# Embedding centred by an added matmul, finer alternation of two kinds of products, and added matmuls before the tail

### What does this kernel compute?

```python
# x 5120x64, adj 5120x5120, first 2048 rows "users", the others "items", all float32
u = par_u[0] * par_u[1] * (diag_u[:, None] * x[:nu] @ W_u) + x[:nu]
i = par_i[0] * par_i[1] * (diag_i[:, None] * x[nu:] @ W_i) + x[nu:]
e = concatenate([u, i])
h = adj @ (adj.T @ e)
out = (h - mean(h)) * rsqrt(var(h) + 1e-5) * ln_gamma + ln_beta + x
result = layernorm(x + out)       # rows of 64, eps 1e-5
```

### Which lines change?

The four steps of VectorE and the one of GpSimd per batch of e become two of VectorE: the weights are centred once (the mean over their columns is taken off), and the term x is centred by a second matmul for each panel pair, of the turned x with the constant I - 1/64, into PSUM banks of its own. c2 holds that constant for two panels. The weights are loaded before the constants; the vectors and the diagonal are spread before the second batch of x is turned. Blocks from the fourth on run in four alternations of four slots; the third block's first four slots follow straight on the second block's last, and y of the fourth block is turned later. Seven matmuls with an unused result stand before the last groups of the normalisation.

```diff
-        gamma_ps = bank[5][:, 264:265]
-        zeros_ps = bank[5][:, 0:P]
+        xc_ps = [bank[5], bank[7]]
+        diag_ps = bank[7][:, 272:272 + NT]
+        vec_ps = bank[7][:, 128:128 + 2 * D + 4]
+        gamma_ps = bank[7][:, 264:265]
+        zeros_ps = bank[7][:, 0:P]
+        spare_ps = bank[5][:, 256:256 + P]
...
+        def w_block(h):
+
+            return w2[h * D:(h + 1) * D, :].rearrange("p (g c) -> p g c", g=2)[:, :, h * D:(h + 1) * D]
+
...
         def _(pool):
-            for k in range(NBATCH):
-
-                pool.wait_ge(e_summed, k + 1)
-                e_k = by_panel(e_all[:, k * BATCH * D:(k + 1) * BATCH * D])
-                nc.gpsimd.tensor_tensor(e_k, e_k, on_rows(e_sum[k % 2]), ALU.add).then_inc(e_ready, 1)
+
+            nc.gpsimd.memset(c2, 0.0).then_inc(c2_zeroed, 1)
+            pool.wait_ge(c2_zeroed, 1)
+            pool.wait_ge(const_in, 16)
+            for h in range(2):
+                at = slice(h * D, (h + 1) * D)
+                nc.gpsimd.tensor_copy(c2[at, at], fold_sb[at, :]).then_inc(c2_ready, 1)
...
+            for h in range(2):
+                act.dma_start(w_block(h),
+                              weights.rearrange("(g d) c -> d g c", g=2)).then_inc(w_in, 16)
             act.dma_start(const_sb, constants).then_inc(const_in, 16)
-            for h in range(2):
-                act.dma_start(w2[h * D:(h + 1) * D, :].rearrange("p (g c) -> p g c", g=2)[:, :, h * D:(h + 1) * D],
-                              weights.rearrange("(g d) c -> d g c", g=2)).then_inc(w_in, 16)
...
+            dve.wait_ge(w_in, 32)
+            for h in range(2):
+                at = slice(h * D, (h + 1) * D)
+                nc.vector.tensor_reduce(w_mean[at, :], w_block(h), AXIS.X, ALU.add).then_inc(w_summed, 1)
+            dve.wait_ge(w_summed, 2)
+            nc.vector.tensor_scalar(w_mean, w_mean, -1.0 / D, None, ALU.mult).then_inc(w_meant, 1)
+            dve.wait_ge(w_meant, 1)
+            for h in range(2):
+                mean = w_mean[h * D:(h + 1) * D, :].rearrange("p (g d) -> p g d", d=1).to_broadcast([D, 2, D])
+                nc.vector.tensor_tensor(w_block(h), w_block(h), mean, ALU.add).then_inc(w_ready, 1)
+
             dve.wait_ge(vec_spread, 1)
+            dve.wait_ge(diag_t, 1)
             nc.vector.tensor_copy(vec_sb[:, :], vec_ps).then_inc(vec_ready, 1)
             dve.wait_ge(vec_ready, 1)
             nc.vector.tensor_tensor(par_prod, par[:, 0:4:2], par[:, 1:4:2], ALU.mult).then_inc(scale_ready, 1)
             nc.vector.tensor_copy(gamma_col[:, :], gamma_ps).then_inc(gamma_ready, 1)
-            dve.wait_ge(diag_t, 1)
             dve.wait_ge(scale_ready, 1)
...
             for k in range(NBATCH):
                 dve.wait_ge(xw_ready, k + 1)
-                nc.vector.tensor_tensor(by_panel(e_tmp[k % 2]), by_panel(xw_ps[k % 2][:, :]),
+                e_k = e_all[:, k * BATCH * D:(k + 1) * BATCH * D]
+                nc.vector.tensor_tensor(by_panel(e_k), by_panel(xw_ps[k % 2][:, :]),
                                         on_rows(row_scale[:, k * BATCH:(k + 1) * BATCH]), ALU.mult).then_inc(e_scaled, 1)
                 dve.wait_ge(e_scaled, k + 1)
-                dve.wait_ge(x_in[k], 16)
-                e_k = e_all[:, k * BATCH * D:(k + 1) * BATCH * D]
-                nc.vector.tensor_tensor(e_k, e_tmp[k % 2], x_batch(k), ALU.add).then_inc(e_added, 1)
-                dve.wait_ge(e_added, k + 1)
-                if k >= 2:
-                    dve.wait_ge(e_ready, k - 1)
-                nc.vector.tensor_reduce(e_sum[k % 2], by_panel(e_k), AXIS.X, ALU.add).then_inc(e_reduced, 1)
-                dve.wait_ge(e_reduced, k + 1)
-                nc.vector.tensor_scalar(e_sum[k % 2], e_sum[k % 2], -1.0 / D, None, ALU.mult).then_inc(e_summed, 1)
+                nc.vector.tensor_tensor(e_k, e_k, xc_ps[k % 2][:, :], ALU.add).then_inc(e_ready, 1)
...
             y_after = {R: 0, FIRST[1] + R: 1, FIRST[2]: 2}
-            for b in range(3, LAST):
+            for b in range(4, LAST):
                 y_after[FIRST[b - 1] + SA[b - 1] + R] = b
 
             y_after[FIRST[LAST] + 1] = LAST
+            y_after[FIRST[3]] = 3
             for b in range(NB):
                 for k in range(2 * SA[b]):
                     if FIRST[b] + k in y_after:
                         turn_y(y_after[FIRST[b] + k])
                     turn(b, k)
-                    if 3 <= b < 3 + NBATCH and k == SA[b] + R:
+                    if 3 <= b < 3 + NBATCH and k == SA[b] + 4:
                         mean_c(b - 3)
...
             def embed(k):
                 pe.wait_ge(xt_ready, k + 1)
                 if k >= 2:
-                    pe.wait_ge(e_scaled, k - 1)
+                    pe.wait_ge(e_ready, k - 1)
+                if k == 1:
+
+                    pe.wait_ge(scale_ready, 2)
                 g = 0 if k * BATCH < NU else 1
                 for j in range(BATCH // 2):
-                    mm = pe.matmul(xw_ps[k % 2][:, j * P:(j + 1) * P], xt_sb[k % 2][:, j * P:(j + 1) * P],
-                                   w2[:, g * P:(g + 1) * P], start=True, stop=True)
+                    at = slice(j * P, (j + 1) * P)
+                    pe.matmul(xw_ps[k % 2][:, at], xt_sb[k % 2][:, at], w2[:, g * P:(g + 1) * P], start=True, stop=True)
+                    mm = pe.matmul(xc_ps[k % 2][:, at], xt_sb[k % 2][:, at], c2, start=True, stop=True)
                 mm.then_inc(xw_ready, 1)
...
-            def product(b, k):
-
+            def product(b, k0, k1):
+
+                for k in range(k0, k1):
+                    multiply_slot(b, k)
+
+            def multiply_slot(b, k):
                 n = FIRST[b] + k
...
-            def chunk(b, c):
-                for k in range(SA[b] * c, SA[b] * (c + 1)):
-                    product(b, k)
-                    if b == LAST and c == 1 and k == SA[b] + 4:
-                        turn_h(0)
-                        turn_h(1)
-                    if b == LAST and c == 1 and k == SA[b] + 5:
-                        sum_squares(0)
-                        sum_squares(1)
-
 
             pe.wait_ge(zeros_made, 1)
             for i in range(8):
@@ -722,41 +735,68 @@
 
             pe.wait_ge(const_in, 16)
             turn_x(0)
-            turn_x(1)
-            pe.wait_ge(w_in, 32)
-            pe.wait_ge(w_zeroed, 1)
-            embed(0)
             spread_vec()
             turn_diag()
+            turn_x(1)
+            pe.wait_ge(w_ready, 2)
+            pe.wait_ge(w_zeroed, 1)
+            pe.wait_ge(c2_ready, 2)
+            embed(0)
+            embed(1)
             turn_x(2)
-            embed(1)
+            behind(0, 0)
+            embed(2)
             turn_x(3)
-            embed(2)
+            behind(0, 1)
+            embed(3)
             turn_x(4)
-            embed(3)
-            behind(0, 0, 1)
+            behind(0, 2, 3)
             embed(4)
-            behind(0, 2, 3, 4, 5, 6, 7, 8, 9)
+            behind(0, 4, 5, 6, 7, 8, 9)
 
 
             behind(1, 0, 1)
-            chunk(0, 0)
+            product(0, 0, 4)
             behind(1, 2, 3, 4)
-            chunk(0, 1)
+            product(0, 4, 8)
             behind(1, 5, 6, 7, 8, 9)
             behind(2, 0, 1)
-            chunk(1, 0)
+            product(1, 0, 4)
             behind(2, 2, 3, 4, 5, 6, 7, 8, 9)
-            chunk(1, 1)
-            behind(3, 0, 1)
-            for b in range(2, NB):
-                chunk(b, 0)
-                if b + 1 < NB:
-                    behind(b + 1, *range(2 if b == 2 else 5, 10))
-                chunk(b, 1)
-                if b + 2 < NB:
-                    behind(b + 2, 0, 1, 2, 3, 4)
-
+            product(1, 4, 8)
+            product(2, 0, 4)
+            behind(3, 0, 1, 2)
+            product(2, 4, 8)
+            behind(3, 3, 4, 5, 6)
+            product(2, 8, 12)
+            behind(3, 7, 8, 9)
+            product(2, 12, 16)
+            behind(4, 0, 1, 2, 3, 4)
+            for b in range(3, LAST):
+                product(b, 0, 4)
+                behind(b + 1, 5, 6)
+                product(b, 4, 8)
+                behind(b + 1, 7, 8, 9)
+                product(b, 8, 12)
+                if b < PREV:
+                    behind(b + 2, 0, 1)
+                product(b, 12, 16)
+                if b < PREV:
+                    behind(b + 2, 2, 3, 4)
+
+            product(LAST, 0, 13)
+            turn_h(0)
+            turn_h(1)
+            product(LAST, 13, 14)
+            sum_squares(0)
+            sum_squares(1)
+            product(LAST, 14, 16)
+
+
+            pe.wait_ge(sd_ready, 1)
+            for i in range(7):
+                mm = pe.matmul(spare_ps, e_all[:, 0:P], e_all[:, P:2 * P], start=True, stop=True)
+            mm.then_inc(warmed, 1)
             for k in range(2, 4):
                 turn_h(k)
```

More of the change, by code:

```diff
@@ L79, in gnn_layer @@
         eps = stat[:, 2:3]
-        e_sum = [stat[:, 8:16], stat[:, 16:24]]
+        w_mean = stat[:, 8:10]
         c_sum = stat[:, 24:24 + NT]
```

(16 more changed lines are left out.)

### Where does the old version spend its time?

One profiled execution on the slowest core, in us unless ns is written; L12 is line 12 of the kernel. 1 busy time (PEld: TensorE's weight loads), 2 busy tenths in 40 slices (PEclk: granted clock), 3 DMA queues, 4 the chain that ended last, 5 costly groups with the idle time before them and its releaser, 6 DMA issues.

```text
span 412.5 us, 15127 instructions
## 1 busy us (share of the span) xinstructions
PE 389.0 (94%) x7046; PEld 260.3 (63%) x7046; DVE 265.5 (64%) x258; ACT 107.8 (26%) x267; POOL 92.3 (22%) x105
## 2 busy tenths in 40 slices
PE   7969999979999999999999999999999999999981
PEld 6856766555666656665666666556566656666771
DVE  2996750591376484948558493946749483999555
ACT  2112220701340161143016113401611340153232
POOL 0310030203058303204030411403041130303232
PEclk9998999998999999999999999999999999999975
DMA  8999999999267959795886979598697969000003
GB/s 251 348 349 362 385 386 386 386 384 387 104 224 289 310 207 378 246 388 195 327 305 214 377 244 387 174 349 287 229 331 252 390 227 336 2 4 5 2 27 102
DMA packets 61300, 108.63 MB, mean 263 GB/s; under 512 B 2219, under 2 KB 15148, under 8 KB 61238
## 3 DMA queue, kind: packets, MB, share of 16 engines
q1 hardware_dynamic: 60784, 107.49, 73.2%
q10 hardware_dynamic: 454, 0.19, 0.2%
HBM read 106.35 MB, written 1.31 MB: 261 GB/s over the span
## 4 chain that ended last, share of the span: by engine, by line
PE 82%; DVE 10%; issue 2%; ACT 2%; DMA 1%; POOL 0%; ACTq 0%; DVEq 0%
PE psum L638 40%; PE psum L677 39%; DVE turned L489 5%; ACT y_rep L371 2%; PE psum L691 2%; PE psum L699 1%; DMA ring<-in_weights_dram 1%; DVE e_all L467 1%; DVE stat L471 1%; DVE ring L462 1%; DVE stat L520 0%; DVE h_sums L574 0%; POOL h_sums L313 0%; DVE x_all L563 0%; DVE y_rep L554 0%
## 5 line engine op out<-in xcount | busy, mean ns | idle before, releaser
L489 DVE STREAM_TRANSPOSE turned<-ring 128x1280 f32<-128x1280 f32 x136 | 192.6, 1477 | 63.2 <-PE psum L677 63.1
L638 PE MATMUL psum<-ring,e_all 128*64 128x256 f32 (+1 forms) x1760 | 180.0, 363 | 1.4 <-POOL e_all L288 0.6
L677 PE MATMUL psum<-turned,y_rep 32*64 32x320 f32 x4352 | 160.3, 434 | 8.1 <-issue 4.7
L638 PEld LDWEIGHTS psum<-ring,e_all 128*64 128x64 f32 x1760 | 120.6, 138 | 61.7 <-issue 12.5
L677 PEld LDWEIGHTS psum<-turned,y_rep 32*64 32x64 f32 x4352 | 99.3, 133 | 65.2 <-issue 16.8
L313 POOL TENSOR_TENSOR h_sums<-h_new,h_sums 128x320 f32<-128x320 f32 x76 | 63.6, 870 | 280.6 <-ACT h_new L384 280.6
L371 ACT COPY y_rep<-y_own 32x256 f32<-32x256 f32 (+1 forms) x160 | 62.7, 392 | 94.8 <-DVE y_own L499 92.9
L384 ACT COPY h_new<-psum 128x320 f32<-128x320 f32 x76 | 30.5, 428 | 166.8 <-PE psum L677 146.7
L499 DVE STREAM_TRANSPOSE y_own<-psum 128x256 f32<-128x256 f32 (+1 forms) x11 | 4.6, 418 | 61.3 <-PE psum L638 61.3
L489 DVE STREAM_TRANSPOSE ring<-ring 128x1280 f32<-128x1280 f32 x24 | 33.7, 1473 | 0.3
L677 PE MATMUL psum<-ring,y_rep 32*64 32x320 f32 x768 | 26.6, 429 | 0.0
(11 more groups left out here) (52 smaller groups left out, 77.4 us busy)
## 6 DMA issues: line engine op xcount, KB each, us to landing
ring<-in_adj_dram SPq DMA_DIRECT2D x90, 1024.0 KB, 11.3
ring<-in_adj_dram SPq DMA_DIRECT2D x20, 512.0 KB, 9.2
x_all<-in_x_dram SPq DMA_DIRECT2D x5, 256.0 KB, 6.1
out_dram<-x_all SPq DMA_DIRECT2D x2, 384.0 KB, 2.5
out_dram<-x_all SPq DMA_DIRECT2D x2, 256.0 KB, 2.4
ring<-in_constants_dram ACTq DMA_DIRECT2D x1, 96.0 KB, 3.2
ring<-in_weights_dram ACTq DMA_DIRECT2D x2, 32.0 KB, 4.4
ring<-in_diags_dram ACTq DMA_DIRECT2D x1, 20.0 KB
```

The lines of the kernel that those rows point to most:

```text
L489: nc.vector.transpose(slot(n).rearrange("p (m t i) -> p t m i", i=Q, m=GA), of.rearrange("p t (m j) -> p t m j", j=Q)).then_inc(t_ready, 1)
L638: mm = pe.matmul(y_ps(b)[D * c:D * (c + 1), 0:cols], e_all[:, t * D:(t + 1) * D], panels(b)[:, t, cols * c:cols * (c + 1)], start=(t == 0) ...
L677: mm = pe.matmul(h_ps(b, chunk)[g][D * h:D * (h + 1), 0:PW], y_rep[b % 2][rows, m * D:(m + 1) * D], by_half[rows, i, h], start=(m == 0), s ...
```

### How long did it take before?

| what | before |
|---|---|
| median of 3 runs (lowest, highest) | 414.15 us (411.35, 415.26) |
| profiled execution, its span | 414.31 us, 412.5 us |
| TensorE matmul busy | 389.0 us, 94% |
| VectorE, ScalarE, GpSimd busy | 265.5, 107.8, 92.3 us |
| TensorE matmuls busy, 20 to 30 us | 7.14 of 10 us |
| TensorE idle before the first product | 2.89 us |
| granted TensorE clock 33 to 35 us | 0.51 |
| granted TensorE clock 397 to 404 us | 0.50 |
| VectorE's steps for one batch of e (third batch) | 0.69, 1.05, 0.70, 0.04 us |
| product run of 8 slots, most, and the one at 145 us | 8.80, 9.25 us |
| product run of 4 slots at 40 us | 4.49 us |
| multiply, five loads of 512 columns | 8.78 us |
| last four groups of matmuls, 395.78 to 403.63 us | 2.07, 2.35, 1.92, 1.51 us |

### What was predicted before the run?

The prediction took TensorE as the bound (389.0 us busy of a 412.5 us span). It summed +0.7 +4.0 +0.4 -2.7 = +2.4 us, so 416.5 us, and gave 416.0 us as likeliest, range 410.0 to 420.0.

### Faster or slower?

Change in run time: +1.5%.

The changed kernel takes 419.18 us (median of 4 runs, 417.58 to 419.46), the kernel before 412.75 us beside it; the ratio is 1.0146, with a 95% interval of 1.0097 to 1.0194. It is slower by about 1.5%. The profiled spans are 412.5 and 417.3 us: 4.8 us more. The gap between 6.4 and 4.8 us is the kernel before's profiled execution, which took 414.31 us, 1.6 us above its median.

A forecast was written before the change was run, and what follows sets the result against it.

The forecast's parts named there:

- The start's cost: Embedding before the first product: 20 more matmuls make that product start 1 to 2 us later, partly returned by less half clock; +0.7 us.
- the tail's gain: Last four groups of the normalisation: added matmuls fill a 1.84 us idle and keep full clock, 7.85 us to about 5; -2.7 us.
- the third block's cost: Between second and third blocks' products: TensorE waits for ScalarE without two loads' matmuls, +3.5 us plus lower clock; +4.0 us.
- the alternation: Long product runs split into four-slot runs: hidden VectorE delays give -2 us, sixteen more switches cost +2.4 us; +0.4 us.
- what the forecast hoped for: At the first product: a shorter idle may return part of the 1.8 us that half clock cost it (6.26 against 4.49).
- perhaps half a microsecond of lower clock: Third block's first product: a possible clock loss after TensorE's wait, about half a microsecond on top of +3.5 us.
- the five delays by VectorE's mean: Five long product runs held 0.45 us each for VectorE's mean (9.25 against 8.80 us); four-slot runs hide it, -2 us.

### Why the time came out inside the forecast range, and not for the sizes that were given

The forecast was 416.0 us in a range of 410 to 420, as a sum of +2.4 us. Measured were 419.18 us, 6.4 us over the kernel before in the medians and 4.8 us in the profiled spans: inside the range, near its upper end, and 1.5% slower, an outcome that had been given a chance of 0.27 against 0.55 for a change within 1%. The sum had four terms. The start's cost was forecast 5.7 us too small and the tail's gain 2.1 us too large; the third block's cost was forecast 1.7 us too large, and the alternation, forecast as a small cost, was a gain, 3.8 us better. That the total came out within range is in good part luck, since these misses cancel down to 2.4 us.

**The main causes of the slowdown** are two, and each is shown by undoing it in the changed kernel. With the whole start put back the kernel took 409.48 us, 9.7 us less than the changed kernel; with only the two loads' matmuls put back between the second and third blocks' products it took 412.47 us, 6.7 us less, level with the kernel before (ratio 1.0007, 0.9974 to 1.0040). With both put back it took 407.89 us, 1.1% under the kernel before: what is left of the change, the finer alternation and the tail's matmuls together, is a gain. The 9.7 and 6.7 us can't be added: both together gave 11.3 us. In the profiled executions each of the two holds 1.7 us from the tail, where the changed kernel met half clock and these runs did not, though neither edit touches the tail; the start itself is 7.2 us and the third block 6.1 us by the traces.

**The start, forecast at +0.7 us, cost 5.8 us at the first product (31.1 to 36.9 us) and 6.4 us at the end of the second block.** That TensorE would pace the embedding in place of VectorE was right: VectorE waits 2 to 3 us for it at each of the last three batches. Without the 20 matmuls that centre x the first product started 6.4 us sooner and the time was 410.86 us. That is not all the matmuls' doing. In that execution the embedding also began 1.2 us sooner; from its begin to the last batch it took 13.2 us in place of 18.4, so the matmuls are worth 5.2 us there. With the constants loaded first in both kernels they are worth 4.4 us (13.2 against 17.6). The forecast had 5.3 us for them (its own price of 1.16 us for four gives 5.8), which is near enough.

The step that was mis-sized is the begin. The forecast had the last batch ready at 24.8 us and named no later begin and no half clock for the embedding. The batch was ready at 29.2 us, 4.4 us later, and 3.8 of these are the begin: the embedding started at 10.84 us and not at 7.08. It also ran its first ten matmuls at a granted clock of 0.50, up to about 15 us (a matmul each 0.43 us against 0.22). The constants, loaded after the weights, came in at 7.75 us, and TensorE stood for 2.96 us. It would be wrong to lay the late begin on the order of the loads alone: with the constants loaded first again the time was 418.04 us and the embedding began at 10.25 us. TensorE's program order has the vectors and the diagonal ahead of the second turn of x, and it then waited for those loads, 1.19 and 1.20 us. VectorE had the centred weights ready at 8.1 us in that trace, so about 2 us of the late begin (an estimate from 10.25 and 8.1 us) come from what stands ahead of the embedding in TensorE's order. Keeping the matmuls but putting the vectors and the diagonal behind the first embedding was not tried. The late begin costs only together with the added matmuls: without them an embedding that began at 9.61 us still gave the first product at 30.5 us, since VectorE's work on a batch had fallen from 2.6 to 1.4 us (the forecast had it 0.9 us less).

The clock did give back what the forecast hoped for: after a shorter idle (1.97 against 2.89 us) the first product took 4.57 us and not 6.26. But from there to the end of the second block the changed kernel took 41.2 us against 38.9, with a pause of 1.09 us in the middle of a product at 48.8 us (the trace with the two loads put back has the same), so that the 1.7 us were lost again. Why was not found.

**The third block, forecast at +4.0 us, cost +2.3 us net.** The mechanism was as forecast. ScalarE copies y (6.6 us) before it moves the second block's last sums, so the product may not start; TensorE idles 3.26 us where two loads' matmuls stood. What was given as "perhaps half a microsecond of lower clock" was 2.7 us: the next 120 records took 8.02 us, and 5.34 with the two loads put back. The pause and the clock make 6.0 us, and the stretch fell by 6.1 us (43.7 to 37.6) in that run. The net is smaller than this, since something else in the same stretch gains: with the two loads in place it took 37.6 us against 41.4 in the kernel before. There a pause of 1.90 us inside a product, at 90.60 us, was followed by a granted clock of 0.70 from 94 to 98 us, in the next loads' matmuls. Whether the finer alternation, the later turn of y for the fourth block or chance took this pause away, no run shows.

The Trainium skill, "TensorE: Matmul & The Clock Gate", section "HAM oscillation — how this bites in real kernels", tells of waits between bursts of matmuls after which the clock is throttled, so that a wait costs more than its length. The traces agree: the wait of 3.3 us before the third block's product slowed the records behind it in all five traces that have it (6.77, 6.81 and 8.02 us for the next 120, 8.53 and 9.05 us for all 128), against 5.34 and 5.62 us for the 120 in the two that filled it with matmuls.

**The alternation, forecast at +0.4 us, gained 3.4 us** (267.9 to 264.5 us from the third block's end to the normalisation, and 264.5 to 265.5 in all the runs that keep it). The step that failed was the count of what the long runs lost. Only the five delays by VectorE's mean were priced (0.45 us each, 2 us). Of the 13 product runs of 256 records in this stretch ten took longer than the 8.80 us of the others, by 7.8 us together; 5.7 us of that went in five runs that lost 1.0 to 1.4 us each (9.86 us at 126.44 us), with a pause in mid-run that the chain can only call issue (0.32 us there). None of these is in the chain of the changed kernel in this stretch. The price of a further alternation was put at 0.15 us and was 0.33 us (a block at 35.8 us against a floor of 35.2 us with two fewer): the forecast had only the products' half of it, and splitting the loads' matmuls costs as much again. The 13 further alternations cost 4.4 us in this stretch, and 7.8 less 4.4 is the 3.4 us. Why the pauses in mid-run vanish with shorter runs was not found. That the gain is the alternation's is read from the traces, and from a single one of the kernel before, in an execution 1.6 us above that kernel's median; no run had the alternation undone alone.

**The tail, forecast at -2.7 us, gave -0.6 us.** The added matmuls did as forecast for what follows them: four groups in 4.63 us against 7.85. From the last product's end to the end of the span it was 16.2 us against 18.5, so 2.3 us of those 3.2 reached the end. But in this profiled execution the last two product slots ran at half clock and took 1.7 us more (4.10 against 2.41). This happened without a pause ahead of it, in this trace and in that with the constants first. In four other runs with the same tail code those slots took 2.41 us, and the stretch from the normalising matmuls to the end was 24.7 us against 27.0 before. The tail's matmuls were not taken out alone, so their gain is the traces' and not a median's.

### What carries over to other kernels?

Taking work from VectorE and giving it to TensorE pays only while TensorE is not about to become the one that paces that stretch: count its matmuls there from the first load that it must wait for, in its program order, and not from where they began before. Matmuls that seem out of place between two dependent products may be the filler of a wait that another engine's order makes; move them only after looking at what that engine does first. And price a pause of TensorE with the clock that follows it, which here nearly doubled it (3.3 us of wait, 2.7 us of half clock). It is a risk and not a fixed price: pauses of 2 us were followed by half clock in one trace of five.

### What did the hardware show that was not expected?

- The same place may meet half clock in one kernel and not in another: the first product took 4.57 us after a pause of 1.97 or 1.98 us in four traces, and 6.26 us after one of 1.98 us in the trace with only the constants loaded first. After 2.77 and 2.89 us it took 7.36 and 6.26 us.
- The clock also fell with TensorE busy all along: 0.50 from 398 to 400 us in the changed kernel, in 32-row products that follow a group of 128-row ones; their 64 records took 4.10 us. Of eight traces, three had a longer time than 2.41 us there (4.10, 4.10 and 3.42).
- Product runs of 256 records had pauses in mid-run of 0.3 to 0.8 us in the steady part that no semaphore explains; runs of 128 records in the same part had none in the changed kernel.
